# Accumulating the expert outputs of a mixture-of-experts stage in SBUF instead of by accumulating DMA

## The diff under test

The expert outputs are summed in an SBUF tile `zfsb` (Python name `zacc`, 128 x 16384 f32): the first expert's tiles are copied into it, the others' are added from PSUM. The accumulating DMAs, their staging tile and the waits for them are gone. The final stage loads the attention part from DRAM as before and adds the SBUF sum to it with one more VectorE instruction for each tile. To make room, four tiles of the first stages are freed before the expert stage, `gact` has one buffer of 1,024 columns in place of two (the next Silu waits until VectorE has read it), and the product goes into `Abuf` and is multiplied there in place of in `atmp`.

```diff
--- before.py
+++ after.py
@@ -160,16 +160,16 @@
 
     top = ExitStack()
     xn = top.enter_context(nc.sbuf_tensor("xn", [128, DC * OWN], BF16))
-    wfm = top.enter_context(nc.sbuf_tensor("wfm", [8, OWN], F32))
     wfmb = top.enter_context(nc.sbuf_tensor("wfmb", [8, OWN], BF16))
     ones64 = top.enter_context(nc.sbuf_tensor("ones64", [65, 128], BF16))
     id_sb = top.enter_context(nc.sbuf_tensor("id_sb", [128, 128], BF16))
-    alibi_sb = top.enter_context(nc.sbuf_tensor("alibi_sb", [128, 1024], F32))
-    cqd = top.enter_context(nc.sbuf_tensor("cqd", [128, OWN], BF16))
-    sqd = top.enter_context(nc.sbuf_tensor("sqd", [128, OWN], BF16))
 
 
     ab = ExitStack()
+    wfm = ab.enter_context(nc.sbuf_tensor("wfm", [8, OWN], F32))
+    alibi_sb = ab.enter_context(nc.sbuf_tensor("alibi_sb", [128, 1024], F32))
+    cqd = ab.enter_context(nc.sbuf_tensor("cqd", [128, OWN], BF16))
+    sqd = ab.enter_context(nc.sbuf_tensor("sqd", [128, OWN], BF16))
     K01 = ab.enter_context(nc.sbuf_tensor("K01", [128, L], BF16))
     K23 = ab.enter_context(nc.sbuf_tensor("K23", [128, L], BF16))
     Vt = [ab.enter_context(nc.sbuf_tensor(f"V{k}", [128, 64 * 65], BF16)) for k in range(KV)]
@@ -832,15 +832,15 @@
         top.close(); _lp.__exit__(None, None, None)
         return nc
 
+    e_sc = ExitStack()
+    zacc = e_sc.enter_context(nc.sbuf_tensor("zfsb", [128, 16384], F32))
     c_sc = ExitStack()
     sel_sb = c_sc.enter_context(nc.sbuf_tensor("sel_sb", [8, 1024], BF16))
     w1sb = c_sc.enter_context(nc.sbuf_tensor("w1sb", [128, 2 * 12288], BF16))
     w2sb = c_sc.enter_context(nc.sbuf_tensor("w2sb", [128, 2 * 6144], BF16))
     Abuf = c_sc.enter_context(nc.sbuf_tensor("Abuf", [128, 6 * 2048], BF16))
-    gact = c_sc.enter_context(nc.sbuf_tensor("gact", [128, 2048], F32))
+    gact = c_sc.enter_context(nc.sbuf_tensor("gact", [128, 1024], F32))
     wbc = c_sc.enter_context(nc.sbuf_tensor("wbc", [128, 2048], BF16))
-    atmp = c_sc.enter_context(nc.sbuf_tensor("atmp", [128, 1024], BF16))
-    zst3 = c_sc.enter_context(nc.sbuf_tensor("zst3", [128, 4096], F32))
     PA1 = c_sc.enter_context(nc.psum_tensor("PA1", [128, 1024], F32))
     PA2 = c_sc.enter_context(nc.psum_tensor("PA2", [128, 1024], F32))
     PB1 = c_sc.enter_context(nc.psum_tensor("PB1", [128, 1024], F32))
@@ -872,6 +872,7 @@
     t_h1_done = {}
     t_eo_done = {}
     v_last_eoevac = 0
+    v_gact_rd = 0
     for e in range(NE):
         buf = e % 2
         r.wait("tensor", gw[buf], dg_w[e])
@@ -912,19 +913,24 @@
                 r.inc_last("tensor", T)
                 t_h1 = T.v
                 r.wait("scalar", T, t_h1)
-                r.op("scalar", "activation", gact[:, half * 1024:(half + 1) * 1024],
+                if v_gact_rd:
+                    r.wait("scalar", V, v_gact_rd)
+                r.op("scalar", "activation", gact[:, :],
                      P2[:, :], AF.Silu, inc=[(S, 1)])
                 s_si = S.v
                 r.wait("vector", S, s_si)
                 acol = j * 2048 + half * 1024
                 if e < 8:
-                    r.op("vector", "tensor_mul", atmp[:, :], P1[:, :],
-                         gact[:, half * 1024:(half + 1) * 1024])
-                    r.op("vector", "tensor_mul", Abuf[:, acol:acol + 1024], atmp[:, :],
+                    r.op("vector", "tensor_mul", Abuf[:, acol:acol + 1024], P1[:, :],
+                         gact[:, :], inc=[(V, 1)])
+                    v_gact_rd = V.v
+                    r.op("vector", "tensor_mul", Abuf[:, acol:acol + 1024],
+                         Abuf[:, acol:acol + 1024],
                          wbc[:, half * 1024:(half + 1) * 1024], inc=[(V, 1)])
                 else:
                     r.op("vector", "tensor_mul", Abuf[:, acol:acol + 1024], P1[:, :],
-                         gact[:, half * 1024:(half + 1) * 1024], inc=[(V, 1)])
+                         gact[:, :], inc=[(V, 1)])
+                    v_gact_rd = V.v
                 v_A_done[(j, half)] = V.v
         v_A_done.pop((-1, 0), None)
         t_h1_done[e] = T.v
@@ -937,11 +943,6 @@
         eo_idx = 0
         v_eo_evac = {}
         for dc in range(DC):
-            zb = (dc % 2) * 2048
-            if dc >= 2:
-                r.wait("vector", ga[dc % 2], dg_acc[(e, dc - 2)])
-            elif e > 0:
-                r.wait("vector", ga[dc % 2], dg_acc[(e - 1, dc + 6)])
             for half in range(2):
                 P1 = PA1 if (eo_idx % 2 == 0) else PB1
                 if eo_idx >= 2:
@@ -957,16 +958,15 @@
                 r.inc_last("tensor", T)
                 t_eo = T.v
                 r.wait("vector", T, t_eo)
-                r.op("vector", "tensor_copy",
-                     zst3[:, zb + half * 1024: zb + half * 1024 + 1024], P1[:, :],
-                     inc=[(V, 1)])
+                zcol = dc * 2048 + half * 1024
+                if e == 0:
+                    r.op("vector", "tensor_copy", zacc[:, zcol:zcol + 1024],
+                         P1[:, :], inc=[(V, 1)])
+                else:
+                    r.op("vector", "tensor_add", zacc[:, zcol:zcol + 1024],
+                         zacc[:, zcol:zcol + 1024], P1[:, :], inc=[(V, 1)])
                 v_eo_evac[eo_idx] = V.v
                 eo_idx += 1
-            v_z3evac[(e, dc)] = V.v
-            r.wait("gpsimd", V, V.v)
-            r.op("gpsimd", "dma_start", z_d[dc, :, :], zst3[:, zb:zb + 2048],
-                 accum_op=ALU.add, inc=[(ga[dc % 2], 16)])
-            dg_acc[(e, dc)] = ga[dc % 2].v
         t_eo_done[e] = T.v
         v_last_eoevac = V.v
         if e + 2 < NE:
@@ -977,13 +977,13 @@
             dg_w[e + 2] = gw[buf].v
         v_A_done = {(5, 0): v_A_done[(5, 0)], (5, 1): v_A_done[(5, 1)]}
         v_A_done = {(-1, 0): v_A_done[(5, 0)], (-1, 1): v_A_done[(5, 1)]}
-    ga_fin = (ga[0].v, ga[1].v)
 
     if phases <= 3:
         _dbg_z(r, nc, out_d, z_d, sdbg, (T, V, S), all_dma)
     r.emit(nc)
     c_sc.close()
     if phases <= 3:
+        e_sc.close()
         top.close(); _lp.__exit__(None, None, None)
         return nc
 
@@ -999,8 +999,6 @@
 
     r = Rec(SELFS)
     r.auto_chain("vector", True)
-    r.wait("sync", ga[0], ga_fin[0])
-    r.wait("sync", ga[1], ga_fin[1])
     z_r = z_d.rearrange("dc p t -> p dc t")
     v_used = {}
     t_tr4 = {}
@@ -1018,6 +1016,10 @@
         if tb >= 2:
             r.wait("vector", T, t_tr4[tb - 2])
             r.wait("vector", so[tb % 2], ds_out[tb - 2])
+        r.op("vector", "tensor_add",
+             zin[:, bb:bb + 1024].rearrange("p (dc c) -> p dc c", dc=DC),
+             zin[:, bb:bb + 1024].rearrange("p (dc c) -> p dc c", dc=DC),
+             zacc[:, :].rearrange("p (dc t) -> p dc t", dc=DC)[:, :, tb * 128:(tb + 1) * 128])
         r.op("vector", "tensor_copy", zhi[:, bb:bb + 1024], zin[:, bb:bb + 1024])
         r.op("vector", "tensor_copy", zhi32[:, bb:bb + 1024], zhi[:, bb:bb + 1024])
         r.op("vector", "tensor_sub", zlo[:, bb:bb + 1024], zin[:, bb:bb + 1024],
```

## The computation

```python
h = jnp.einsum('td,ehd->teh', xf, W1)
y, g = jnp.split(h, 2, axis=-1)
eo = jnp.einsum('teh,edh->ted', y * jax.nn.silu(g), W2)
z = jnp.einsum('te,ted->td', w_dense, eo)
z = z + _gated_mlp(xf, Ws1, Ws2)
```

## Baseline

| | us |
|---|---|
| time, median of 3 runs | 4547.45 (4543.77 to 4550.86) |
| the profiled execution's own time | 4545.86 |
| its span on the slowest core (core 0) | 4544.3 |
| spans of the cores 0 to 7 | 4544.3, 4500.8, 4538.4, 4491.9, 4500.0, 4544.3, 4497.0, 4540.8 |
| PE / DVE / ACT busy on core 0 | 3074.9 (68%) / 1232.2 (27%) / 1438.4 (32%) |
| window 2800 to 4350 us of core 0, expert stage: PE busy, granted clock | 1312.4, 0.93 |
| window 4350 to 4540 us of core 0, final stage: PE busy, granted clock | 28.0, 0.50 |

### Profiler output for the unedited kernel

One profiled execution on the slowest core, in us unless ns is written; L12 is line 12 of the kernel. 1 busy time (PEld: TensorE's weight loads), 2 busy tenths in 40 slices (PEclk: granted clock), 3 DMA queues, 4 the chain that ended last, 5 costly groups with the idle time before them and its releaser, 6 DMA issues. The chain is left out here.

```text
span 4544.3 us, 37205 instructions; the slowest of 8 cores (4491.9 to 4544.3 us)
## 1 busy us (share of the span) xinstructions
PE 3074.9 (68%) x12536; PEld 1146.5 (25%) x12536; DVE 1232.2 (27%) x1803; ACT 1438.4 (32%) x1561; POOL 90.1 (2%) x109
## 2 busy tenths in 40 slices
PE   3333333232788898777888885898789888989911
PEld 1111111110112222211222222343333333434411
DVE  4555545553200000131000001222222322322222
ACT  1111111101557898555778880010001001000000
POOL 0000000000000000000000000000000000000000
PEclk7556566555768999987899997999899989999955
DMA  3111111102000000000000006435633663364343
GB/s 75 54 51 42 58 47 47 37 24 37 1 1 1 1 1 1 28 10 1 1 1 1 1 1 121 77 56 100 116 61 56 116 109 55 69 116 75 58 123 116
DMA packets 75431, 220.06 MB, mean 48 GB/s; under 512 B 5736, under 2 KB 28264, under 8 KB 65008
## 3 DMA queue, kind: packets, MB, share of 16 engines
q0 software_dynamic: 33952, 136.34, 17.9%
q1 hardware_dynamic: 41296, 81.34, 5.8%
HBM read 169.43 MB, written 100.66 MB: 59 GB/s over the span
## 5 line engine op out<-in xcount | busy, mean ns | idle before, releaser
L67 ACT ACTIVATE PT_B<-PS_B,alibi_sb 128x1024 bf16<-128x1024 f32 x626 | 694.7, 1110 | 392.1 <-PE PS_B L67 391.9
L67 PE MATMUL PS_B<-Qpair,K 64*128 64x512 bf16 x1252 | 421.2, 420 | 168.7 <-ACT PT_B L67 149.5
L67 ACT ACTIVATE PT_A<-PS_A,alibi_sb 128x1024 bf16<-128x1024 f32 x428 | 477.1, 1115 | 101.1 <-PE PS_A L67 72.2
L67 PE MATMUL PA<-xn,w1sb 128*128 128x512 bf16 x1920 | 442.1, 390 | 31.7 <-DVE wbc L67 27.8
L67 PE MATMUL PB<-xn,w1sb 128*128 128x512 bf16 x1920 | 424.2, 379 | 0.0
L67 PE MATMUL PVB<-PT_B,V 128*65 128x512 bf16 x1252 | 422.3, 423 | 0.0
L67 PE MATMUL TP<-id_sb,xntm 128*128 128x128 bf16 x640 | 80.9, 306 | 495.4 <-DVE xntm L67 361.9
L67 ACT ACTIVATE gact<-PA 128x1024 f32<-128x1024 f32 x60 | 61.5, 1024 | 1021.7 <-PE PA L67 1021.7
L67 PE MATMUL PA<-Abuf,w2sb 128*128 128x512 bf16 x960 | 251.8, 418 | 158.9 <-DVE zst L67 125.3
L67 ACT ACTIVATE lns<-vvs,eps_sb 128x1 f32<-128x1 f32 x80 | 23.5, 294 | 828.1 <-DVE vvs L67 828.1
L67 PE MATMUL PVA<-PT_A,V 128*65 128x512 bf16 x856 | 274.4, 403 | 10.9 <-ACT PT_B L67 10.9
(11 more groups left out here) (121 smaller groups left out, 2341.7 us busy)
## 6 DMA issues: line engine op xcount, KB each, us to landing
zacc<-zst POOLq DMA_DIRECT2D x80, 1024.0 KB, 9.1
xt<-xb SPq DMA_DIRECT2D x64, 512.0 KB, 3.6
w1sb<-w1t POOLq DMA_DIRECT2D x10, 3072.0 KB, 24.3
w2sb<-w2t POOLq DMA_DIRECT2D x10, 1536.0 KB, 15.8
xt<-xown SPq DMA_DIRECT2D x16, 512.0 KB, 3.6
zacc<-zst SPq DMA_DIRECT2D x16, 512.0 KB, 2.6
zin<-zacc SPq DMA_DIRECT2D x16, 512.0 KB, 4.8
xtb<-xown SPq DMA_DIRECT2D x16, 512.0 KB, 5.6
```

The lines of the kernel that those rows point to most:

```text
L67: ins = getattr(e, m)(*a, **kw)
```

## Forecast, written ahead of the run

TensorE was taken to set the pace in the expert stage, stalled by VectorE's waits for accumulating transfers. Terms -125 - 13 - 9 + 21 = -126 us took 4547 to about 4421 us, range 4398 to 4448.

## On the chip

Faster: a run takes 2.7% less time than it did.

The kernel is faster: ratio to the kernel before 0.9726, 95% interval 0.9696 to 0.9757, which from 4546.15 us (the median of before in this comparison) is 4422 us. The profiled execution took 4404.81 us; the comparable executions ran from 4404 to 4455 us (median 4425.2), and in the four above 4420 us two to four cores end some 15 to 60 us after the others and show a granted clock of 0.807 to 0.813, where the others but for one show 0.813 to 0.819; what lowers it stays open.

A forecast was written before the change was run, and what follows sets the result against it.

The forecast's parts named there:

- Wait for the eviction: Expert stage, down projection: TensorE's 142.4 us wait for VectorE falls by about 125 us, leaving about 1.9 us nine times.
- Slow restarts of the matmuls: Expert stage: matmuls into PA average 418 ns against 380 into PB, 30.4 us over 960; 13 us more go.
- The end of the expert stage: Last copy to the final stage's first load: 11.5 us pass; with no transfer to wait for, about 9 us go.
- The final stage's added instruction: Final stage, tiles one after another: one more 1.22 us add plus about 0.1 us chaining, 16 times, costs 21 us.
- The forecast of -126 us: Whole kernel: the sum -125 - 13 - 9 + 21 us, from 4547 to about 4421 us.
- No cost from the one `gact` buffer and the product in place: Expert stage: both edits cost nothing, since VectorE is done long before the next Silu.
- An f32 add from SBUF and PSUM lasts as long as the copy: Expert stage: the add replacing the copy is as the final stage's osb add, 1.22 us, so VectorE keeps up with TensorE.
- Cores that waited less gain less: All cores: those that wait less for DMA gain less from the change; no size given.
- the others would not take the lead: Cores that wait less for DMA end some 45 us earlier before the change and shouldn't become the slowest.
- The danger named, a lower clock for a TensorE without pauses: Expert stage: clock 0.82 in place of 0.93 adds about 180 us, giving about 4600 us; chance of slower 0.03.

## Review

### Why the prediction was right

The main cause: TensorE no longer waits for VectorE, which had waited for one of two staging buffers to come back from its accumulating DMA. With all those transfers kept but eight buffers in place of two, the kernel took 0.9718 of the time of before (interval 0.9655 to 0.9781), against 0.9726 (0.9696 to 0.9757) for the change, and TensorE's wait for the evictions was 14.1 us in both, where it had been 142.4. The two times agree also because the final stage there waits 21 us for the last transfers to land, about what the changed kernel pays for its added instruction. So it is the wait for a buffer that cost the time, and the DMA traffic cost time through it.

Point by point, on the slowest cores of the two profiled executions:

- Wait for the eviction: the forecast took 125 us off and left 1.9 us at the end of each of nine experts. Measured 142.4 to 14.1 us, 128 less; 1.6 us are left at the end of each.
- Slow restarts of the matmuls: 13 us expected, 22.6 measured (the matmuls into one PSUM tile went from 251.8 to 229.2 us, 418 to 390 ns each). The step was mis-sized: half of the difference between the two PSUM tiles had been put down to the start of each down projection, which stays; by the measurement that is a quarter (7.7 of 30.4 us). The rest belonged to stalls in the middle, such as one in which TensorE waited 15.83 us and then took 4.70 us for 12 matmuls that take 2.75 us otherwise. The granted clock was 1.00 before that stall, 0.50 (the lower of the two levels, 1.2 GHz) in the first 3.5 us after it, and then 1.00 again.
- The end of the expert stage: 9 us expected; the last eviction to the first load of the final stage fell from 11.5 to 0.3 us, 11.2 less.
- The final stage's added instruction: plus 21 us expected, 19.5 measured (214.1 to 233.6 us). With that add alone left out, the stage took 213.5 us. The add is not hidden because each tile's loads are issued only after the tile before is done: after the change, for one, an add ends at 4298.6 us and the next tile's first load is issued at 4299.1.
- The sum of these, -128 - 23 - 11 + 20 = -142 us, agrees with the spans (4544.3 to 4403.2 us, 141 less), with a small remainder: the expert stage shortened by 165.7 us, 3.6 us more than its three terms explain, and it began 5.1 us later. The eight cores' starts differ by 6 us among themselves before and by 12 after, so this is scatter.
- The forecast of -126 us is as near to the measured ratio, which gives -125 us, partly by luck. In the profiled executions the gain was 141 us, 15 more than forecast, as too small a gain was expected in the expert stage; but the median of the changed kernel's comparable executions lies 20 us above the profiled one.
- No cost from the one `gact` buffer and the product in place: with these alone the kernel took 1.0026 of before (0.9979 to 1.0073), with about the same waits (242.5 us for the transfers, 137.0 us for the evictions).
- An f32 add from SBUF and PSUM lasts as long as the copy, 1222 against 1225 ns: as read from the final stage's add.
- Cores that waited less gain less, as forecast: on the four cores that ended last before (0, 2, 5 and 7) TensorE had waited 134.8 to 142.4 us for the evictions, and they became 140 to 147 us shorter; on the four others it had waited 93.0 to 100.5 us, and they became 94 to 111 us shorter. With 14.1 us of that wait left on every core, the spread of the eight spans fell from 52 to 14 us. That the others would not take the lead did not hold, at no cost: core 6, which had ended at 4497.0 us, is now the slowest by 1.2 us. Why in each pair of neighbours (0 and 1, 2 and 3, and so on) one core waited longer was not settled.
- The danger named, a lower clock for a TensorE without pauses, did not come in the profiled execution: granted clock 0.95 over the expert stage of its slowest core, before 0.93. The row, with PE, PEld, DVE, ACT and POOL busy, then clock, DMA share and GB/s:

```profile
2800.00:4233.00 1433.00, 1291.45 (x5856) 578.11 (x5856) 451.48 (x429) 122.77 (x120) 13.59 (x16) 0.95 0.19 36
```

Why two buffers were too few: TensorE fills a buffer in 2 x 2.59 = 5.2 us, and the accumulating transfer took 9.1 us in the median to land. On the slowest core VectorE's wait was longest, 12.8 to 18.2 us, in the eight experts in which a 3 MB load of weights was issued from the same engine just ahead of the first transfer; in the two last experts, which have no such load, no wait was longer than 4.7 us. With plain writes of the same size in place of the accumulating ones (the sum over the experts is left out) the landing fell to 4.3 us, VectorE's wait from 231 to 71.8 us and the kernel's time to 0.9819 (0.9797 to 0.9842) of before; what stayed was one wait of 6.7 to 9.6 us behind the weight load in each of the eight experts. So two causes fed the wait, adding at the destination and the weight load ahead; enough buffers, or no transfer at all, remove it. Whether the load delays the transfer by its place in the queue or by its share of the DMA engines was not tested.

For the plain write of 1 MB the Trainium skill's page "DMA: Bandwidth & Descriptors", section "Anatomy of one DMA — SWDGE (gpsimd) path", gives a fit of 2.0 us plus bytes over 436e3, an estimate of 4.4 us; the 4.3 us measured agree. The accumulating transfer's 9.1 us are twice that.

### What to carry to other kernels

Ask of a DMA not how much it moves but who waits for its buffer: here 84 MB of transfers cost TensorE 128 us of waiting with two buffers and none with eight, where only the 21 us until the last of them had landed were left. When a stage keeps its sum on chip, look at what the next stage then has to add: where its tiles run one after another, every instruction on that chain counts in full, here 16 times 1.26 us. An idle stretch of TensorE can cost more than its length, since matmuls after it may begin at the lower clock: here 23 us on top of 128. That part doesn't shrink with the total: with plain writes TensorE waited 63.4 us in place of 142.4, and the matmuls were as slow on average as before (417 ns), as one long wait in each expert was left.

### What was not expected of the hardware

- A DMA that adds at its destination took 9.1 us to land where a plain write of the same 1 MB from the same queue took 4.3 us, and the queue's share of the DMA engines' time was 17.9% against 12.0% for the same 136.34 MB. From these shares and the spans, 4544.3 and 4452.1 us, an estimate is 3.5 us more of all 16 engines' time for each of the 80 transfers; the rest of the 4.8 us may be waiting for the transfer before, which no run separates. The profile's HBM total is 169.43 MB read in both, and also in the changed kernel, which has no accumulating transfer, so whatever is read at the destination does not show in this total.
- With eight buffers the median transfer landed after 24.8 us and the `w2sb` loads after 37.4 us (before 15.8), and in the expert stage TensorE and VectorE waited for neither after the first weights, which come ahead of all transfers; only the final stage's first load waited, 21 us, for the last transfers.
